# A gated linear recurrence and a feed-forward block on eight cores: first projection in plain float32, new order of the second group, less on GpSimd

## The chip, the cores and the metric

The kernel runs on one Trainium2 chip, on all 8 cores. Each core works on one of the 8 sequences of the batch and doesn't talk to the others. The metric is the time of one execution on the device in microseconds (us), that of the slowest core. Engines: PE is TensorE, DVE is VectorE, ACT is ScalarE, POOL is GpSimd, SP issues the transfers.

## The reference, cut to what matters

For one sequence x has 1024 tokens and 256 channels; H is 384, a convolution has 4 taps.

```
xn   = (x - mean) / sqrt(var + 1e-5)                 # over the channels
gate = xn Wg^T;  u = xn Wi^T                         # 256 -> 384
y    = causal depthwise convolution of u (4 taps) + conv_b
ig   = sigmoid(y lru_Wi^T + bi);  rg = sigmoid(y lru_Wg^T + bg)
alpha = exp(-8 softplus(lam) rg);  beta = sqrt(1 - alpha^2 + 1e-6)
h_t  = alpha_t h_(t-1) + beta_t ig_t y_t             # a recurrence over the tokens
attn = (gelu(gate) h) Wo^T                           # 384 -> 256
xr, xk = mu xn_t + (1 - mu) xn_(t-1), with mu_r and mu_k
ffn  = sigmoid(xr W_r^T) * (relu(xk W_k^T)^2 W_v^T)
out  = x + attn + ffn
```

## The kernel before, in words

Everything is kept with channels on the partitions: xt is the transposed xn (2 blocks of 128 channels), u, y, the gates, the decay alpha, hb and z have 3 blocks. The tokens are worked on in two groups, A and B, of 512; A is begun in two halves of 256. Each engine has one list of instructions, written out by hand, and they meet at semaphores, one per kind of result. So an instruction that waits holds up all that stand behind it on its engine.

TensorE makes two kinds of products. `full_product` (L309) takes float32 operands; k, r, v and the output (Wo) use it, and in the trace each such matmul of 512 columns shows as two instructions. `product` (L296) splits both operands into a rounded high part (fp32r) and the rest (low): high by high, low weight by high, high weight by low, three matmuls per block; u, gate (Wg), ig (lru_Wi) and rg (lru_Wg) use it. `gate_product_as_y_comes` (L410) makes the same product in the order in which the blocks of y come. High parts of weights are made by ScalarE (`round_weight`, L512), low parts by GpSimd (`split_weight`, L868). xt_hi comes from ScalarE, xt_lo from VectorE (`split_xt`, L693).

The order on TensorE (L487 to L508): 9 warm-up matmuls on the identity, transposes and u of A in halves, gate A, k A, r A, ig A, rg A (with the transposes of B behind its first block), u B, v A, gate B, k B, r B, rg B, v B, the first half of A's output, ig B, the second half, B's output. PSUM has three areas, psA and psB of three banks and psC of two; who may write next in one is what most of TensorE's waits say.

VectorE makes the statistics and xn (`statistics`, `variance`, `normalise`), the difference of neighbouring tokens (L699), `mix_k` and `mix_r`, the three later taps of the convolution (L728; the first comes with ScalarE's `take_u`, L537), the high and low parts of y, beta ig y, the scan over the tokens (L833, L853), receptance times v (L771), and the sums at the end. For group B it waits for rstd, which GpSimd makes with a power (L910). GpSimd also has the end of softplus (`softplus_end`, L881, 19 small steps in a chain), the sum of A's residual (L914), alpha squared for B (L917) and z for two of B's three blocks (L921).

ScalarE takes results out of PSUM, rounds, and makes gelu, tanh (for the sigmoids), exp and sqrt; each change of function set is a table load, put ahead by `preload_table`. For A it makes alpha and its square with two exponentials (L585, L588). W_v is halved on the way (L518), since a sigmoid is a half of tanh plus one.

SP issues the loads at once, x of A first, then Wi, the parameters, Wg, W_k, W_r, lru_Wi, lru_Wg, x of B, W_v, Wo; then the residual x_t once xn of a group is there, and five stores of the output.

Of the kernel before, what the change touches and what calls it, by code (L numbers as in the profile page):

```python
# [11 lines left out]
P = 128  # L12
T = 512
# [9 lines left out]
WARM_UP = 9  # L23
# [34 lines left out]
def hawk_rwkv_block(nc: bass.Bass, x: bass.AP, x_t: bass.AP, weights: bass.AP, params: bass.AP, out_t: bass.AP, D, H):  # L58
# [20 lines left out]
    with ExitStack() as ctx:  # L79
# [22 lines left out]
        oA_psum = psA  # L102
        oB_psum = [psA[:, 2, :], psB[:, 0, :]]
# [3 lines left out]
        w_lo = sb("w_lo", [P, STOTAL], F32R)  # L107
        par = sb("par", [P, PTOTAL])
# [4 lines left out]
        full_c = sb("full_c", [P, KH])  # L113
# [4 lines left out]
        table_probe = sb("table_probe", [P, 1 + 7])  # L118
# [25 lines left out]
        a2 = sb("a2", [P, KH, T])  # L144
        alpha = sb("alpha", [P, KH, T])
        z = [sb(f"z{g}", [P, KH, T]) for g in range(GROUPS)]

        w_full = sb("w_full", [P, FTOTAL])
# [7 lines left out]
        def full(name):  # L156
# [3 lines left out]
        raw = {"Wi": flat(hb[A], 0, WI), "Wg": flat(hb[A], WI, 2 * WI),  # L160
               "W_k": full("W_k"), "W_r": full("W_r"), "W_v": flat(z[B], 0, KD * D),
               "lru_Wi": flat(a2, 0, KH * H), "lru_Wg": flat(hb[B], 0, KH * H), "Wo": full("Wo")}
# [18 lines left out]
        def full_weight(name, k, a, b):  # L181
            n = WCOL[name][2]
            at = FCOL[name] + k * n
            return w_full[:, at + a:at + b]
# [10 lines left out]
        wv_halved = sem("wv_halved")  # L195
# [16 lines left out]
        XT_STEP = (0, KD, 2 * KD)  # L212
        xt_ready = sem("xt_ready")
        xt_hi_ready = sem("xt_hi_ready")
        xt_lo_ready = sem("xt_lo_ready")
        xt_taken = sem("xt_taken")
# [20 lines left out]
        a2_ready = sems("a2_ready", KH)  # L237
# [11 lines left out]
        v_taken = sem("v_taken")  # L249
        residA_added = sem("residA_added")  # L250
        residB_added = sem("residB_added")
# [9 lines left out]
        def _(sp_eng):  # L261
# [10 lines left out]
            for name in ("Wg", "W_k", "W_r", "lru_Wi", "lru_Wg"):  # L272
                load_weight(name)
# [18 lines left out]
        def _(pe):  # L292
            def mm(dst, lhs, rhs, start=False, stop=False):
                return nc.tensor.matmul(dst, lhs, rhs, start=start, stop=stop)  # L294

# [39 lines left out]
            def project_u_half(n, after_first=None):  # L335

                t = half_tokens[n]

                def passes(tile, rhs, k, start=False, stop=False):
                    for c in range(KH):  # L340
                        e = mm(psA[:, c, t], weight(tile, "Wi", k, c * P, (c + 1) * P), rhs[:, k, t],
                               start=start, stop=stop)
                        if stop and n == 1:
                            e.then_inc(u_ready[c], 1)

                if n == 0:
                    pe.wait_ge(w_hi_ready["Wi"], 1)
                for k in range(KD):
                    pe.wait_ge(xt_hi_ready, XT_STEP[n] + k + 1)
                    passes(w_hi, xt_hi, k, start=(k == 0))  # L350
                if n == 0:
                    pe.wait_ge(w_lo_ready["Wi"], 1)
                for k in range(KD):
                    passes(w_lo, xt_hi, k)
                if after_first:
                    after_first()
                pe.wait_ge(xt_lo_ready, n + 1)
                for k in range(KD):
                    passes(w_hi, xt_lo, k, stop=(k == KD - 1))

            def project_u(g):
                pe.wait_ge(xt_hi_ready, XT_STEP[2] + 1)
# [5 lines left out]
            def project_gate(g):  # L368
# [5 lines left out]
                for c in range(KH):  # L374
                    last = product(gate_psum[g][:, c, :], "Wg", c, xt_hi, xt_lo)
# [592 lines left out]
```

## Time and profile before

| | us |
|---|---|
| median of 3 runs (lowest, highest) | 93.02 (92.17, 93.08) |
| the profiled execution, own time | 92.44 |
| its span, first to last instruction of its slowest core (core 5) | 90.6 |
| spans of the eight cores | 88.4 to 90.6 |

The span is what the views of the trace show; the execution's own time has some 1.8 us around it. Times in the rows below are from the start of the span.

### The profile page before, as it was taken

The numbers are of one execution on the slowest core, as the hardware profiler recorded it, in microseconds if no ns is written. First come the engines' busy times: TensorE is split into PE (matmuls) and PEld (weight loads), VectorE is DVE, ScalarE is ACT, GpSimd is POOL, SyncE is SP. The second block draws the span as 40 slices with busy tenths as digits, with TensorE's granted clock in tenths as the row PEclk, the third lists the DMA queues.
The fourth block names the chain that finished last, engine by engine and source line by source line (L and its number), as shares of the span: only waits on it lengthen the run. The fifth ranks groups of instructions, "written<-read, shape, count | busy, mean of one in ns | idle before, by whom it ended". The sixth has DMA issues, their size and how long they took to land.

```text
span 90.6 us, 923 instructions; the slowest of 8 cores (88.4 to 90.6 us)
## 1 busy us (share of the span) xinstructions
PE 82.4 (91%) x304; PEld 56.4 (62%) x304; DVE 70.7 (78%) x104; ACT 53.7 (59%) x75; POOL 31.0 (34%) x40
## 2 busy tenths in 40 slices
PE   3974789999999999999999999999999999997950
PEld 3953579985446888888755864468854488642300
DVE  0285988999999997559703699999996976999960
ACT  6019245499494965493099999999029999400000
POOL 3004913800000498888800006900003850067000
PEclk9999555999999999999999999999999999999999
DMA  2999999800000000510000000000000000200035
GB/s 23 316 181 328 327 292 326 291 6 0 0 7 0 4 0 0 173 59 0 0 4 0 0 0 0 7 0 0 0 0 0 0 0 2 114 0 0 0 152 195
DMA packets 3140, 6.36 MB, mean 70 GB/s; under 512 B 448, under 2 KB 704, under 8 KB 3136
## 3 DMA queue, kind: packets, MB, share of 16 engines
q1 hardware_dynamic: 3136, 6.31, 22.5%
q8 instruction: 2, 0.03, 0.1%
q14 instruction: 2, 0.02, 0.1%
HBM read 5.26 MB, written 1.05 MB: 70 GB/s over the span
## 4 chain that ended last, share of the span: by engine, by line
DVE 42%; ACT 18%; POOL 13%; issue 9%; DMA 6%; PE 5%; POOLq 2%; SPq 1%; DVEq 0%; ACTq 0%
DVE y L734 14%; DMA hb<-weights 6%; POOL sp L886 5%; DVE xk L713 4%; ACT alpha L585 4%; ACT L599 3%; DVE xn L689 3%; DVE std L818 3%; DVE hb L833 3%; DVE y_hi L742 2%; DVE y_lo L746 2%; PE psA L294 2%; POOL sp L887 2%; ACT a L579 2%; PE psB L294 2%
## 5 line engine op out<-in xcount | busy, mean ns | idle before, releaser
L734 DVE SCALAR_TENSOR_TENSOR y<-u,par,y 128x512 f32<-128x512 f32 x18 | 14.7, 859 | 5.2 <-ACT y L542 5.2
L870 POOL TENSOR_TENSOR w_lo<-hb,w_hi 128x768 fp32r<-128x768 f32 (+1 forms) x3 | 6.3, 2102 | 19.3 <-ACT w_hi L514 19.2
L294 PE MATMUL psA<-z,w_full 128*128 128x512 f32 x18 | 8.6, 603 | 0.6 <-POOL z L921 0.6
L599 ACT ACT_TABLE_LOAD x6 | 7.7, 1283 | 0.8 <-PEq L960 0.7
L917 POOL TENSOR_TENSOR a<-alpha 128x512 f32<-128x512 f32 x3 | 4.1, 1366 | 11.0 <-ACT alpha L585 11.0
L294 PE MATMUL psC<-ksq,w_full 128*128 128x512 f32 x16 | 7.2, 592 | 0.0
L579 ACT ACTIVATE a<-psA,half_bg 128x512 f32<-128x512 f32 x6 | 3.9, 688 | 5.1 <-DVE hb L833 4.1
L914 POOL TENSOR_TENSOR acc<-acc,x_in 128x1024 f32<-128x1024 f32 x1 | 3.5, 3462 | 9.9 <-DVE acc L774 9.9
L294 PE MATMUL psB<-y_hi,w_hi 128*128 128x512 f32 x18 | 6.7, 435 | 0.0
L585 ACT ACTIVATE alpha<-a,half_c 128x512 f32<-128x512 f32 x6 | 4.8, 812 | 3.1 <-POOL full_c L893 3.1
L294 PEld LDWEIGHTS psA<-z,w_full 128*128 128x128 f32 x18 | 3.2, 189 | 5.1 <-issue 2.9
L294 PE MATMUL psA<-y_hi,w_hi 128*128 128x512 f32 x18 | 6.4, 418 | 0.0
L294 PE MATMUL psA<-xt_hi,w_hi 128*128 128x256 f32 (+1 forms) x18 | 5.2, 393 | 1.2 <-ACT xt_hi L530 1.2
L294 PE MATMUL psA<-y_hi,w_lo 128*128 128x512 f32 x18 | 5.9, 391 | 0.0
L294 PE MATMUL psA<-xt_hi,w_lo 128*128 128x256 f32 (+1 forms) x18 | 5.3, 406 | 0.6 <-POOL w_lo L870 0.6
L294 PE MATMUL psB<-y_hi,w_lo 128*128 128x512 f32 x18 | 5.9, 390 | 0.0
L689 DVE TENSOR_SCALAR xn<-x_in,mean_var,rstd 128x256 f32<-128x256 f32 x8 | 5.4, 732 | 0.6 <-POOL rstd L910 0.5
L853 DVE TENSOR_TENSOR_SCAN hb<-alpha,hb 128x512 f32<-128x512 f32 x3 | 5.6, 1874 | 0.1
L294 PE MATMUL psB<-ident 128*128 128x128 f32 x18 | 4.2, 430 | 1.5 <-POOL minus_half L899 1.5
L921 POOL TENSOR_TENSOR z<-z,hb 128x512 f32<-128x512 f32 x2 | 3.2, 1594 | 6.5 <-DVE hb L853 6.5
L673 DVE BATCH_NORM_STATS2 stats<-x_in 128x6 f32<-128x256 f32 x8 | 2.9, 416 | 3.1 <-DMA x_in<-x 3.1
L713 DVE SCALAR_TENSOR_TENSOR xk<-xr,par,xt 128x512 f32<-128x512 f32 x4 | 5.1, 1320 | 0.1
(112 smaller groups left out, 196.0 us busy)
## 6 DMA issues: line engine op xcount, KB each, us to landing
x_in<-x SPq DMA_DIRECT2D x4, 256.0 KB, 6.0
x_in<-x_t SPq DMA_DIRECT2D x2, 512.0 KB, 5.4
hb<-weights SPq DMA_DIRECT2D x2, 384.0 KB, 5.8
out_t<-acc SPq DMA_DIRECT2D x3, 256.0 KB, 2.1
a<-weights SPq DMA_DIRECT2D x1, 576.0 KB, 8.5
hb<-weights SPq DMA_DIRECT2D x1, 576.0 KB, 9.5
w_full<-weights SPq DMA_DIRECT2D x2, 256.0 KB, 6.8
w_full<-weights SPq DMA_DIRECT2D x1, 384.0 KB, 9.5
```

The costliest lines, as they stand in the source:

```text
L294: return nc.tensor.matmul(dst, lhs, rhs, start=start, stop=stop)
L579: nc.scalar.activation(a2[:, c, :], rg_psum[g][:, c, :], ACT.Tanh, scale=0.5, bias=half_bg[:, c:c + 1]).then_inc(rg_taken[c], 1)
L585: e = nc.scalar.activation(alpha[:, c, :], a2[:, c, :], ACT.Exp, scale=half_c[:, c:c + 1], bias=half_c[:, c:c + 1])
L599: nc.scalar.activation(table_probe[:, 1 + n:2 + n], table_probe[:, 0:1], function)
L689: e = V.tensor_scalar(xn[:, j, :], x_in[g][:, j, :], mean_var[:, j, 0:1], rstd[:, j:j + 1], ALU.subtract, ALU.mult)
L713: e = V.scalar_tensor_tensor(out=dst[:, k, :], in0=xr[:, k, :], scalar=pcol(mu, k), in1=xt[:, k, before], op0=ALU.mult, op1=ALU.add)
L734: V.scalar_tensor_tensor(out=y[:, c, :], in0=u[:, c, at:at + T], scalar=pcol("conv_w", c * TAPS + n), in1=y[:, c, :], op0=ALU.mult, op1=AL ...
L853: V.tensor_tensor_scan(hb[B][:, c, :], alpha[:, c, :], hb[B][:, c, :], hb[A][:, c, T - 1:T], ALU.mult, ALU.add).then_inc(hB_ready[c], 1)
L870: G.tensor_tensor(whole(w_lo, name), raw[name], whole(w_hi, name).bitcast(F32), ALU.subtract).then_inc(w_lo_ready[name], 1)
L886: after(G.tensor_scalar(sp[:, 6, :], sp[:, 6, :], 1.0 / (2 * n + 1), None, ALU.add))
L914: G.tensor_tensor(acc[A][:, :, :], acc[A][:, :, :], x_res[A], ALU.add).then_inc(residA_added, 1)
L917: G.tensor_tensor(a2[:, c, :], alpha[:, c, :], alpha[:, c, :], ALU.mult).then_inc(a2_ready[c], 1)
```

## The change

- Wi is used as it was loaded, in plain float32, for u of A (`project_u_half` reads xt itself, no high or low part). u of B stays split. xt of A is copied once in four pieces (`take_xt_half`); its high part is made later in one go for the gate.
- On TensorE k A and r A come before gate A; in group B the order is gate, rg, ig, then k, r, v; A's output comes whole, behind v B, then B's.
- The four weight splits go from GpSimd to VectorE (Wg, lru_Wi, lru_Wg between A's steps, Wi ahead of B's normalisation). alpha squared is ScalarE's Square for both groups; z of B is all VectorE's. GpSimd keeps softplus and rstd.
- (1 + tanh) times v is written back into v's PSUM, the output products add to it there, and `finish` scales by a half and adds x. W_v and beta are no longer halved.
- a2 and alpha have a tile per group; the raw weights lie elsewhere; W_k is loaded before Wg.
- One more warm-up matmul, and two behind the first transposes.

```diff
-WARM_UP = 9
+WARM_UP = 10
+KEEP_WARM = 2
...
-        gate_psum = [psB, psA]
+        gate_psum = [psA, psA]
-        r_psum = [psA[:, 0:KD, :], psC]
-        ig_psum = [psB, psB]
-        rg_psum = [psA, psA]
-        v_psum = [psC, psC]
+        r_psum = [psB, psA]
+        ig_psum = [psB, psA]
+        rg_psum = [psA, psB]
+        v_psum = [psC[:, :, :], psB[:, 0:KD, :]]
...
-            for name in ("Wg", "W_k", "W_r", "lru_Wi", "lru_Wg"):
+            for name in ("W_k", "Wg", "W_r", "lru_Wi", "lru_Wg"):
...
+            def project_u_half(n, k):
+
+                t = half_tokens[n]
+                pe.wait_ge(xt_taken, n * KD + k + 1)
                 for c in range(KH):
+                    e = mm(psA[:, c, t], full_weight("Wi", k, c * P, (c + 1) * P), xt[:, k, 1 + t.start:1 + t.stop],
+                           start=(k == 0), stop=(k == KD - 1))
...
             def project_gate(g):
                 if g == A:
                     pe.wait_ge(w_lo_ready["Wg"], 1)
-                    pe.wait_ge(xt_taken, 2)
+                    pe.wait_ge(xt_hi_ready, 1)
...
+            def project_out(g, ready):
+
+                K = WCOL["Wo"][1]
+                pe.wait_ge(rv_ready, g + 1)
...
+                        e = nc.tensor.matmul(v_psum[g][:, c, :], full_weight("Wo", k, c * P, (c + 1) * P),
+                                             z[g][:, k, :], start=False, stop=(k == K - 1), skip_group_check=True)
...
             transpose_half(0)
-            project_u_half(0, lambda: transpose_half(1))
-            project_u_half(1)
-            project_gate(A)
+            keep_warm(KEEP_WARM)
+            pe.wait_ge(w_loaded["Wi"], 16)
+            for k in range(KD):
+                project_u_half(0, k)
+            transpose_half(1)
+            for k in range(KD):
+                project_u_half(1, k)
             project_k(A)
             project_r(A)
+            project_gate(A)
             input_gate(A)
+            transpose_B()
             recurrence_gate(A)
-            project_u(B)
+            project_u_B()
             project_v(A)
             project_gate(B)
+            recurrence_gate(B)
+            input_gate(B)
             project_k(B)
             project_r(B)
-            recurrence_gate(B)
             project_v(B)
-            project_out_A(0)
-            input_gate(B)
-            project_out_A(1)
-            project_out_B()
+            project_out(A, oA_ready)
+            project_out(B, oB_ready)
```

The new list of ScalarE from the first u on, and that of VectorE for group A and the end:

```diff
+            preload_table(ACT.Exp, 1)
+            act.wait_ge(setup_dve, 1)
+            nc.scalar.activation(sp[:, 1, :], sp[:, 0, :], ACT.Exp).then_inc(setup_act, 1)
+            act.wait_ge(p_loaded, 16)
+            for c in range(KH):
+                take_u(A, c)
+            round_xt_A()
             round_weight("Wg")
+            square_k(A)
             round_weight("lru_Wi")
             tanh_receptance(A)
             round_weight("lru_Wg")
+            preload_table(ACT.Gelu, 2)
+            gelu_gate(A)
+            round_weight("Wi")
+            preload_table(ACT.Exp, 3)
...
+                tanh_input_gate(A, c)
+            take_xt_B()
...
+                tanh_recurrence_gate(A, c)
+                decay(A, c)
...
+                take_u(B, c)
+            square_alpha(A)
+            preload_table(ACT.Sqrt, 4)
+            beta(A, slice(0, KH)).then_inc(beta_ready, 1)
+            preload_table(ACT.Gelu, 5)
+            gelu_gate(B)
+            preload_table(ACT.Exp, 6)
...
+                tanh_recurrence_gate(B, c)
+                decay(B, c)
...
+            tanh_input_gate(B, 0)
+            square_alpha(B)
+            tanh_input_gate(B, 1)
+            tanh_input_gate(B, 2)
+            preload_table(ACT.Sqrt, 7)
...
+                beta(B, slice(c, c + 1)).then_inc(betaB_ready[c], 1)
             square_k(B)
+            preload_table(ACT.Exp, 8)
             tanh_receptance(B)
```

```diff
+            difference(XT_A, HT, HT)
             mix_k(A)
             mix_r(A)
-            convolve(A)
+            tap(A, 2, 0)
+            softplus_begin()
+            tap(A, 2, 1)
+            for n in (1, 0):
+                tap(A, n, 0)
+                tap(A, n, 1)
+            tap(A, 2, 2)
+            split_xt(A)
+            tap(A, 1, 2)
+            split_weight("Wg")
+            tap(A, 0, 2)
+            for c in range(KH):
+                high(A, c)
+            split_weight("lru_Wi")
+            for c in range(KH):
+                low(A, c)
+            split_weight("lru_Wg")
             statistics(2, B, every)
...
+            split_weight("Wi")
             normalise(2, B, every)
...
+                V.scalar_tensor_tensor(out=acc[g][:, c, t], in0=v_psum[g][:, c, t], scalar=0.5,
+                                       in1=x_res[g][:, c, t], op0=ALU.mult, op1=ALU.add).then_inc(ready, 1)
```

GpSimd's queue behind its memsets is then only this:

```diff
             pool.wait_ge(setup_pool, 4)
-            split_weight("Wi")
-            split_weight("Wg")
-            split_weight("lru_Wi")
-            split_weight("lru_Wg")
-
+            softplus_end()
             pool.wait_ge(std_ready, 3)
             G.tensor_tensor(rstd[:, :], std[:, :], minus_half[:, :], ALU.pow).then_inc(rstd_ready, 1)
```

## Rows read from the trace of the kernel before

**Rows 1.** The page, part 1: busy time and share by engine.

```profile
PE 82.4 (91%) x304; PEld 56.4 (62%) x304; DVE 70.7 (78%) x104; ACT 53.7 (59%) x75; POOL 31.0 (34%) x40
```

**Rows 2.** The cores' view: span of a core and its mean granted clock.

```profile
core 5: 90.6 us, clock 0.962
...
core 7: 89.4 us, clock 0.981
```

**Rows 3.** TensorE's timeline, core 5: start, length, instructions, idle before.

```profile
6.39 0.66 PE L322 MATMUL psC<-ident,xn 128*128 128x128 f32 x4 [0.67 <-DVE xn L689]
...
17.18 0.39 PE L294 MATMUL psB<-xt_hi,w_hi 128*128 128x512 f32 x1
...
21.38 3.60 PE L294 MATMUL psC<-xk,w_full 128*128 128x512 f32 x8
24.81 3.60 PE L294 MATMUL psA<-xr,w_full 128*128 128x512 f32 x8
...
34.39 0.39 PE L294 MATMUL psA<-y_hi,w_hi 128*128 128x512 f32 x1
...
41.45 0.39 PE L294 MATMUL psB<-xt_hi,w_hi 128*128 128x512 f32 x1
...
45.64 3.60 PE L294 MATMUL psC<-ksq,w_full 128*128 128x512 f32 x8
...
83.55 1.12 PE L294 MATMUL psA<-z,w_full 128*128 128x512 f32 x2 [0.65 <-POOL z L921]
```

**Rows 4.** Windows of core 5, then core 7: us, busy by engine, PEclk, DMA.

```profile
9.50:16.30 6.80, 6.11 (x27) 5.82 (x28) 6.16 (x10) 2.54 (x5) 3.40 (x3) 0.50 0.99 310
...
5.40:8.60 3.20, 0.77 (x5) 0.42 (x4) 1.57 (x6) 1.11 (x3) 0.12 (x1) 0.99 0.91 282
8.60:12.00 3.40, 3.25 (x14) 3.00 (x14) 3.15 (x5) 1.79 (x5) 2.57 (x2) 0.50 0.99 320
```

**Rows 5.** VectorE's timeline, core 5: the last line of it.

```profile
87.38 0.76 DVE L862 TENSOR_TENSOR acc<-psB,acc 128x256 f32<-128x256 f32 x2
```

**Rows 6.** VectorE's timeline, core 5: prices of its forms.

```profile
8.48 3.30 DVE L689 TENSOR_SCALAR xn<-x_in,mean_var,rstd 128x256 f32<-128x256 f32 x2
...
15.23 3.70 DVE L713 SCALAR_TENSOR_TENSOR xk<-xr,par,xt 128x512 f32<-128x512 f32 x2
18.86 1.40 DVE L713 SCALAR_TENSOR_TENSOR xr<-xr,par,xt 128x512 f32<-128x512 f32 x2
20.18 4.71 DVE L734 SCALAR_TENSOR_TENSOR y<-u,par,y 128x512 f32<-128x512 f32 x7
...
33.21 0.16 DVE L787 TENSOR_SCALAR sp<-sp 128x3 f32<-128x3 f32 x1
...
39.55 1.23 DVE L696 TENSOR_TENSOR xt_lo<-xt,xt_hi 128x1024 fp32r<-128x1024 f32 x1 [2.04 <-ACT xt L534]
```

**Rows 7.** GpSimd's timeline, core 5.

```profile
33.38 1.04 POOL L910 TENSOR_TENSOR rstd<-std,minus_half 128x4 f32<-128x4 f32 x1
...
39.73 1.13 POOL L886 TENSOR_SCALAR sp<-sp 128x3 f32<-128x3 f32 x1
```

**Rows 8.** ScalarE's timeline, core 5; the last line is core 7's.

```profile
6.95 0.84 ACT L514 ACTIVATE w_hi<-hb 128x768 fp32r<-128x768 f32 x1 [1.58 <-DMA hb<-weights]
7.70 0.36 ACT L530 ACTIVATE xt_hi<-psC 128x256 fp32r<-128x256 f32 x1
...
17.21 0.60 ACT L541 ACTIVATE u<-psA 128x512 f32<-128x512 f32 x1 [2.29 <-PE psA L294]
17.70 0.77 ACT L542 ACTIVATE y<-psA,par 128x512 f32<-128x512 f32 x1
...
7.49 0.84 ACT L514 ACTIVATE w_hi<-hb 128x768 fp32r<-128x768 f32 x1 [2.39 <-DMA hb<-weights]
```

**Rows 9.** Timelines of ScalarE and VectorE, core 5, late: betas and a scan.

```profile
72.83 1.94 ACT L594 ACTIVATE a<-a,beta_bias 128x512 f32<-128x512 f32 x3
...
77.72 1.28 DVE L853 TENSOR_TENSOR_SCAN hb<-alpha,hb 128x512 f32<-128x512 f32 x1
```

More of the change, by code:

```diff
@@ L158, in full @@
             return w_full[:, FCOL[name]:FCOL[name] + k * n]
-        raw = {"Wi": flat(hb[A], 0, WI), "Wg": flat(hb[A], WI, 2 * WI),
-               "W_k": full("W_k"), "W_r": full("W_r"), "W_v": flat(z[B], 0, KD * D),
-               "lru_Wi": flat(a2, 0, KH * H), "lru_Wg": flat(hb[B], 0, KH * H), "Wo": full("Wo")}
+        raw = {"Wi": flat(z[B], 0, WI), "Wg": flat(z[B], WI, 2 * WI),
+               "W_k": full("W_k"), "W_r": full("W_r"), "W_v": full("W_v"),
+               "lru_Wi": flat(a2[B], 0, KH * H), "lru_Wg": flat(hb[B], 0, KH * H), "Wo": full("Wo")}
         def whole(tile, name):
@@ L248, in hawk_rwkv_block @@
         v_ready = sem("v_ready")
[L249 to L251 removed]
+        rv_ready = sem("rv_ready")
         oA_ready = sem("oA_ready")
@@ L294, in mm, with keep_warm @@
                 return nc.tensor.matmul(dst, lhs, rhs, start=start, stop=stop)
+            def keep_warm(times):
+                for _ in range(times):
+                    mm(psB[:, 2, 0:P], ident[:, :], ident[:, :], start=True, stop=True)
             def product(dst, name, c, rhs_hi, rhs_lo, lo_sem=None, count=0):
@@ L333, in transpose_B, with project_u_B @@
                 last.then_inc(xt_ready, 1)
-            def project_u_half(n, after_first=None):
+            def project_u_half(n, k):
                 t = half_tokens[n]
[L339 to L362, printed above, removed]
-                for c in range(KH):
-                    pe.wait_ge(ig_taken[c], g)
-                    product(u_psum[g][:, c, :], "Wi", c, xt_hi, xt_lo, xt_lo_ready if c == 0 else None, 3
+                pe.wait_ge(xt_taken, n * KD + k + 1)
+                for c in range(KH):
+                    e = mm(psA[:, c, t], full_weight("Wi", k, c * P, (c + 1) * P), xt[:, k, 1 + t.start:1 + t.stop],
+                           start=(k == 0), stop=(k == KD - 1))
+                    if k == KD - 1 and n == 1:
+                        e.then_inc(u_ready[c], 1)
+            def project_u_B():
+                pe.wait_ge(w_lo_ready["Wi"], 1)
+                pe.wait_ge(xt_hi_ready, 2)
+                for c in range(KH):
+                    pe.wait_ge(ig_taken[c], 1)
+                    product(u_psum[B][:, c, :], "Wi", c, xt_hi, xt_lo, xt_lo_ready if c == 0 else None, 2
                             ).then_inc(u_ready[c], 1)
@@ L651, in _ @@
-            decay(B, KH - 1)
-            preload_table(ACT.Sqrt, 5)
-            for c in range(KH):
-                act.wait_ge(a2_ready[c], 1)
-                half_beta(slice(c, c + 1)).then_inc(betaB_ready[c], 1)
-            preload_table(ACT.Exp, 6)
-            tanh_input_gate(B)
         @block.vector
@@ L801, in _ @@
             normalise(1, A, second)
-            split_xt(0, half_tokens[0])
             dve.wait_ge(halo_ready, 2)
-            difference(0, half_tokens[0])
+            difference(KD, 0, HT)
             dve.wait_ge(p_loaded, 16)
@@ L866, in _ @@
             G = nc.gpsimd
-            def split_weight(name):
-                pool.wait_ge(w_hi_ready[name], 1)
-                G.tensor_tensor(whole(w_lo, name), raw[name], whole(w_hi, name).bitcast(F32), ALU.subtract
-                                ).then_inc(w_lo_ready[name], 1)
             steps = [4]
```

361 lines of the change are left out of this document (150 added, 211 removed).

## The prediction

> **What bounds the kernel now.** I read the shares of the engines first: TensorE is busy 91% of the span, the next is VectorE [rows 1]. The reader is to see there that only TensorE can be the bound over the whole, and that a share doesn't say where it is lost. The cores' view comes next: core 5, the slowest with 90.6 us, has a lower mean clock than core 7 with 89.4 [rows 2]. TensorE's timeline [rows 3] then shows three parts. Up to 17.18 us the first u is made in pieces, with waits for rounded copies and, over 6.8 us, at a granted clock of 0.50, the 1.2 GHz level [rows 4]; core 7 has only 3.4 us of it and 89.4 us. From 17.18 to about 82.7 us the blocks follow each other without a gap: TensorE is the bound. At the end it waits 0.65 us for GpSimd's z [rows 3], and 3.24 us pass from the start of VectorE's last pair (87.38) to the end of the span, most of it the last store [rows 5].
>
> The early part is slow for one more reason. While GpSimd works on a big tile, VectorE stands still: two normalisations took 3.30 us together and the two mix_k 3.70, where the same form for mix_r took 1.40 [rows 6]. GpSimd's split of weights goes to VectorE, so this cover-up of one engine by the other goes too: 3.30 - 1.35 and 3.70 - 1.32 are given back, but what they hold up (the second half of u) has TensorE's first half ahead of it anyway.
>
> **The price list,** from start to start on core 5, all at full clock. A plain float32 block of four products (k, r or v) is 24.81 - 21.38 = 3.43, so 0.857 for 512 columns. A split gate product of 27 matmuls is 34.39 - 24.81 - 3.43 = 6.15. A u or feed-gate product of 18 is 45.64 - 41.45 = 4.19. The transposes of B are 41.45 - 34.39 - 6.15 = 0.9 [rows 3].
>
> **The first u.** 36 rounded matmuls of 256 columns become 12 plain ones. No row has a plain one of 256 columns; half of 0.857 is 0.43, so 5.15 us for all. (From below: 256 rounded columns are 6.15 / 27 / 2 = 0.114, and the 36 that go were 4.1; from above, at half clock, 10.3.) I take 5.15, since the neighbouring rows scale with columns. What goes is the wait for w_hi and w_lo: Wi lands at 6.95 [rows 8], and the first copy of xt needs only the transposes (6.39 + 0.44) and 0.36 on ScalarE, 7.2. One more warm-up is two instructions, at 0.17 each by the four transposes of the same size in 0.66, and stays inside the 0.67 us for which TensorE waited there; KEEP_WARM's four come behind the transposes and take 0.11 to 0.17 each, to 7.3 or 7.5. So the first half runs from 7.3 to 9.9, its transposes to 10.3, ScalarE's copies of 0.36 to 10.95, and the second half ends at 13.3. Before: 17.18 on core 5, 15.3 on core 7.
>
> **Then W_k and W_r.** xk is due at 10.95 + 0.65 (difference) + 1.32 = 12.95, xr at 14.3. Both are there. k and r run 13.3 to 20.15. The two weights are not late: W_k is moved ahead of Wg on SP's queue, the same bytes.
>
> **The gate product of A is where it stops.** It needs the low part of Wg, which VectorE now makes, behind this list from 10.95 on: difference 0.65; mix_k and mix_r 2.64; eight taps of 0.66 (seven took 4.71) 5.3; four small ones of softplus, 0.16 busy and a wait for the last, 0.8; split_xt of 1024 columns 1.15; split of Wg, 768 columns, 0.92 by three quarters of 1.23 [rows 6]. Sum 11.5, with hand-offs 22.6. ScalarE is ahead of it: take_u costs 1.15 a channel [rows 8], so u is taken at 16.3 and Wg rounded by 18.1. TensorE thus stands idle from 20.15 to 22.6, 2.45 us. In the before it had no such stretch here.
>
> **From the gate of A to the end** the order changes, not the work: three products of 4.19, four of 6.15, the transposes 0.9, four plain blocks of 3.43 and twelve plain products of 0.857 for the output make 62.1 us, so 84.7. One wait comes in: the transposes of B are now ahead of the recurrence gate and are due at 33.1 (22.6 + 4.19 + 6.15 = 32.9). VectorE reaches B's statistics behind the splits of lru_Wi and lru_Wg (1.38 each) and three high and three low, std at about 30.6; then rstd on GpSimd 1.04 [rows 7], which may first have to let the split of Wi (0.9) pass, 32.5; four normalisations 1.35, 33.9, last transpose 34.1. Against 33.8 without a wait I take 0.25.
>
> The walk on TensorE then reads, as ends: gate A 26.8, ig A 32.9, transposes 34.1, rg A 40.2, u B 44.4, v A 47.8, gate B 52.0, rg B 58.2, ig B 64.3, k B 67.8, r B 71.2, v B 74.6, output A 79.8, output B 84.9. It holds if the other engines keep ahead:
> u B is taken by 45.8, 1.2 behind its last product; VectorE's nine taps of 0.66 start at 43.3 and go on with high and low to about 52.5, the highs being there at 51.5 for rg B at 52.0. Cover: none to spare, but the lows are asked for 4 us later. ScalarE has the last decay of B at 60.4, the squares and three input gates at 64.9, a table load, betas at 0.65 each [rows 9] to 68.1 and k's two squares at 70.1: v B wants them at 71.2, 1.1 to spare. VectorE follows with three times 0.67 for beta by y, three for the gated sum and three scans of 1.2 [rows 9], 74.2; rv B waits for v B, 76.0; three z of 0.66, 78.0, and output B wants them at 79.8. The new wait for rv_ready hangs on the same row of steps. Finish of A moves behind z and stays beside output B on TensorE.
>
> What is removed on GpSimd (z, squares, residual sum, splits), the second exponential on ScalarE and VectorE's residual sum of B cost TensorE nothing before but the z. What is added (squares of 1536 and one table load on ScalarE, four splits of 4.6 us in all and all of z on VectorE) is in the walk. Where a cover is gone, each us is a us. The five DMAs of the output are the same.
>
> Sum for core 5: 84.7 + 0.25 + 0.2 (hand-over to VectorE) + 3.24 = 88.4. Core 7 has Wi only at 7.49 [rows 8], 0.54 later; I add 0.4 for the slowest core: 88.8.
>
> **The clock.** On core 7 the first drop came at 8.6 us, after 0.77 us of busy TensorE in the 3.2 us before it, and stayed 3.4 us [rows 4]; core 5 had two such stretches. The early waits that led there are gone, but 2.45 idle us have come in at 20 us, and eight cores take the chance. I expect the slowest core to run one such stretch at half clock: +1.7, of which 0.25 is swallowed by the wait of the transposes, so 90.3. The bounds: nothing if no core falls, +2.8 if one falls twice (the second stretch has half of the idle in it).
>
> The Trainium skill ("TensorE: Matmul & The Clock Gate", What's actually happening) says that the throttled state is the default and that activity releases it. By that rule the four KEEP_WARM instructions buy the first half, and nothing is put into the later hole.
>
> The profiled execution took 92.44 for a span of 90.62, so 1.82 lie around it: 92.1. The median shown is 93.02, 0.6% above that execution; I leave my number at the execution's scale, 1.0% under the median. A measurement of this kernel tells about 1% from no change.
>
> **Rivals.**
> (a) No core falls in the hole: 88.8 + 1.8 = 90.6. For it: no fall after the 0.65 wait at the end. Against: core 5 and core 7 both fell in the first 10 us [rows 4], with shorter holes than this one.
> (b) Two stretches at half clock on one core: 90.3 + 1.1 = 91.4, 93.2. Core 5 did just that before.
> (c) Slower: rstd stands behind softplus_end on GpSimd's queue. Its 18 steps now start at 16, beside a VectorE that never rests. A step took 1.13 beside a 1.23 of VectorE [rows 7], so one step passes per VectorE instruction; eighteen such instructions end with the split of lru_Wg at 28.7, before std. If the steps average 1 us, the last ends at 34, rstd at 35.1, the transposes at 36.6: +2.5, 94.6. It decides from 31.5 on. The upper end, 1.2 each, is 99.
> (d) A step of GpSimd, once let in, holds up the next VectorE instruction. Nine steps of 0.2 before the split of Wg would be +1.8: 93.9 to 94. The rows are against it: split_xt beside a step of GpSimd took 1.23 [rows 6, 7], no more than two of 0.66 with their waits. The Trainium skill ("SBUF — State Buffer", Who interferes with whom) says that a VectorE instruction with two SBUF inputs and a GpSimd one exclude each other and that the issue order decides who waits. By that rule (d) is possible at each hand-over.
> (e) The start gives nothing, since the first half of u runs at 1.2 GHz: +2.5 on everything behind it, 93.1.
>
> **Chances.** Forecast (one fall) 0.38, at 92.1, own range 91.4 to 92.8; (a) 0.26; (b) 0.16; (c) 0.11; (d) 0.06; (e) 0.03. Half of the forecast's share counts as faster by over 1% (under 92.1), half as within. Faster 0.19 + 0.26 = 0.45; slower (above 93.95) (c), (d) and a bit of (b) 0.19; within 1% 0.36. Leaving 2 in 10 out, the range goes from just under (a), 90.2, to 94.1, past (b) and (d).
>
> **What would show it.** Right: u ready by 13.5 to 14; no VectorE form above its price before 22; TensorE idle for 2 to 2.5 us ahead of the first Wg matmul, released by VectorE's split; no gap from 35 us to the last matmul; a granted 0.50 for about 3.4 us after the hole. Wrong: a gap of over 0.5 us after 40 us, a transposes' wait of over 1 us (c), mixes or taps longer than 0.75 beside GpSimd's steps (d), or a hole under 1 us, which would put the time below 90.5.

## The result, and the profile after

The kernel after took 101.54 us (median of four, 101.4 to 102.05), the kernel before beside it 93.05 (92.17 to 93.18): 1.0945 times, 95% interval 1.087 to 1.102. It is slower, far above the range of 90.2 to 94.1. The profiled execution took 101.4 us with a span of 99.6. On three chips of the experiments, 11, 13 and 14, most executions, those of the kernel before too, have one die over 1% longer than the other at a lower granted clock, so times from there are medians of such executions and carry no verdict, only e1 excepted.

The page of the kernel after: the span, the shares, TensorE's row and the granted clock in 40 slices of 2.5 us, and the chain that ended last.

```profile
span 99.6 us, 897 instructions; the slowest of 8 cores (98.9 to 99.6 us)
...
PE 94.3 (95%) x298; PEld 63.3 (64%) x298; DVE 63.1 (63%) x108; ACT 56.9 (57%) x76; POOL 16.7 (17%) x29
...
PE   3999899999999999999999999999999999999960
...
PEclk9999988888888888888888888888888888888887
...
PE 77%; DVE 12%; DMA 6%; SPq 1%; ACT 1%; issue 0%; DVEq 0%
```

TensorE is busy 95% where it was 91% [rows 1], and the clock row turns from 9 to 8 in the sixth slice and stays there. The cores' view says that this is not one core's mishap: in before the clocks were 0.962 to 0.998 [rows 2].

```profile
core 4: 99.6 us, clock 0.834
...
die 0 (median of its cores): 99.2 us, clock 0.834
die 1 (median of its cores): 99.3 us, clock 0.834
```

The windows of core 4, TensorE alone, give the moment (PEclk is the granted share of 2.4 GHz):

```profile
core 4: us, PE busy (x), PEclk, DMA share, GB/s
5.00:8.00 3.00, 2.88 (x15) 1.00 0.82 205
8.00:11.00 3.00, 3.00 (x16) 1.00 0.92 317
11.00:12.00 1.00, 0.74 (x3) 1.00 0.95 346
12.00:13.00 1.00, 1.00 (x5) 0.82 0.99 295
13.00:20.00 7.00, 7.00 (x17) 0.81 0.73 257
20.00:30.00 10.00, 9.91 (x33) 0.81 0.01 2
30.00:60.00 30.00, 30.00 (x112) 0.81 0.06 18
60.00:97.00 37.00, 36.31 (x91) 0.81 0.06 21
```

A third level, 0.81 (1.95 GHz), stands between the two that the prediction counted with. In windows of 0.1 us it begins on the eight cores between 11.5 and 12.1 us and lasts to the end on all of them. The profile of before has no such stretch; it fell only to 0.50 [rows 4], and every product after 17 us ran at 1.00. What the level costs is read in TensorE's timeline of the same core:

```profile
7.71 2.86 PE L287 MATMUL psA<-xt,z 128*128 128x256 f32 x12
...
11.26 3.28 PE L287 MATMUL psA<-xt,z 128*128 128x256 f32 x12 [0.26 <-ACT xt L506]
14.36 4.38 PE L287 MATMUL psC<-xk,w_full 128*128 128x512 f32 x8
18.56 4.38 PE L287 MATMUL psB<-xr,w_full 128*128 128x512 f32 x8
23.02 0.55 PE L287 MATMUL psA<-xt_hi,w_hi 128*128 128x512 f32 x1
...
27.87 1.75 PE L287 MATMUL psB<-y_hi,w_hi 128*128 128x512 f32 x6
...
34.96 1.22 PE L328 MATMUL psC<-ident,xn 128*128 128x128 f32 x8
35.91 0.53 PE L287 MATMUL psA<-y_hi,w_hi 128*128 128x512 f32 x1
...
75.13 4.38 PE L287 MATMUL psA<-xr,w_full 128*128 128x512 f32 x8
79.33 4.38 PE L287 MATMUL psB<-ksq,w_full 128*128 128x512 f32 x8
83.53 6.47 PE L459 MATMUL psC<-z,w_full 128*128 128x512 f32 x12
89.83 6.48 PE L459 MATMUL psB<-z,w_full 128*128 128x512 f32 x12
```

From start to start a plain block now takes 79.33 - 75.13 = 4.20 us where it took 3.43 [rows 3], a split product of 27 takes 34.96 - 27.87 = 7.09 for 6.15, an output 6.30 for 5.14. From the first product of gate A (23.02) to the last of the output (about 96.2) lie 73.2 us; the prediction had 62.1 for the same work at full clock. These 11.1 us are more than the whole miss; what went the other way is told below.

### The profile page after: what moved, and what is told of

The parts are those of the page before. It is cut to its first block, busy times and chain, and to the rows that moved or that the text cites. A ratio compares the mean times of both kernels' runs of the same rounds, so it can differ in the third digit from the quotient of the medians.

```text
span 99.6 us, 897 instructions; the slowest of 8 cores (98.9 to 99.6 us)
## 1 busy us (share of the span) xinstructions
PE 94.3 (95%) x298; PEld 63.3 (64%) x298; DVE 63.1 (63%) x108; ACT 56.9 (57%) x76; POOL 16.7 (17%) x29
## 4 chain that ended last, share of the span: by engine, by line
PE 77%; DVE 12%; DMA 6%; SPq 1%; ACT 1%; issue 0%; DVEq 0%
PE psA L287 31%; PE psB L287 27%; PE psB L459 6%; PE psC L459 6%; DMA z<-weights 6%; DVE y L715 5%; PE psC L287 4%; DVE xk L696 1%; DVE xr L696 1%; DVE xt_lo L680 1%; PE psC L328 1%; DVE w_lo L673 1%; SPq L259 1%; DVE xr L689 1%; ACT xt L506 1%; DVE acc L745 0%
## 5 line engine op out<-in xcount | busy, mean ns | idle before, releaser
L579 ACT ACT_TABLE_LOAD x9 | 11.5, 1283 | 0.9 <-PEq L924 0.7
L866 POOL TENSOR_SCALAR sp<-sp 128x3 f32<-128x3 f32 x6 | 9.3, 1558 | 0.5
L287 PE MATMUL psA<-xt,z 128*128 128x256 f32 x24 | 6.1, 408 | 0.4 <-ACT xt L506 0.3
L459 PE MATMUL psB<-z,w_full 128*128 128x512 f32 x12 | 6.5, 699 | 0.0
L459 PE MATMUL psC<-z,w_full 128*128 128x512 f32 x12 | 6.5, 699 | 0.0
L287 PEld LDWEIGHTS psB<-ident 128*128 128x128 f32 x24 | 5.1, 323 | 1.5 <-POOL minus_half L878 1.5
L287 PE MATMUL psA<-xt_hi,w_hi 128*128 128x512 f32 x12 | 5.8, 484 | 0.1
L287 PE MATMUL psA<-y_lo,w_hi 128*128 128x512 f32 x18 | 5.7, 433 | 0.0
L287 PEld LDWEIGHTS psA<-xt,z 128*128 128x128 f32 x24 | 4.6, 200 | 1.4 <-ACT xt L506 0.5
L287 PE MATMUL psA<-xt_hi,w_lo 128*128 128x512 f32 x12 | 5.2, 433 | 0.0
L287 PE MATMUL psB<-y_lo,w_hi 128*128 128x512 f32 x18 | 5.1, 433 | 0.0
```

The costliest lines, as they stand in the source:

```text
L459: e = nc.tensor.matmul(v_psum[g][:, c, :], full_weight("Wo", k, c * P, (c + 1) * P), z[g][:, k, :], start=False, stop=(k == K - 1), skip_g ...
L579: nc.scalar.activation(table_probe[:, 1 + n:2 + n], table_probe[:, 0:1], function)
L866: after(G.tensor_scalar(sp[:, 6, :], sp[:, 6, :], 1.0 / (2 * n + 1), None, ALU.add))
```

## The experiments

A chip isn't chosen, and each group of kernels ran on one. They turned out to differ, so a time is compared only within its group, and the chip's number is given. Clocks at a given time are of cores in one profiled execution of each kernel; mean clocks of a core are there for every execution. "Zeros" are a tile of zeros in place of the weights that TensorE loads.

**Chip 14 (kernel before 94.1 us, 93.42 to 95.56).** Is it the warm-ups, or the plain u, or simply the absence of early holes?

```diff
-WARM_UP = 10
-KEEP_WARM = 2
+WARM_UP = 0        # e2: 9
+KEEP_WARM = 0
```

> The changed kernel without any warm-up matmul (0 and 0 in place of 10 and 2). After the change the granted clock falls from 1.00 to 0.81 on all eight cores between 11.5 and 12.1 us, in the second half of the plain float32 u, and stays there to the end. Theory W (all cores at the full level early and at once bring it): without the warm-ups the first half of u runs at 1.2 GHz, the cores reach 2.4 GHz at different moments, no 0.81 comes, mean clock above 0.95, span about 91. Theory F (the plain float32 u itself brings it): 0.81 again, perhaps some us later, span about 100. Theory D (the density of the whole stream, wherever it starts, brings it): 0.81 again, later than 12 us, span 98 to 101.

> The changed kernel with the 9 warm-up matmuls of before and no KEEP_WARM. Theory W in its narrow form (the extra warm-ups brought it): no 0.81, span about 90. Theories F and D: 0.81 from 12 us on as with them, span 99.

e1 94.92 us (94.53 to 95.89), 1.009 times before; e2 93.63 in one execution. Both had 0.81, but only in stretches: with no warm-up from 17.4 to 26.6 us on cores 0 to 3 and again from 74.3 us for 4 us, and from 20.7 to 36.1 on cores 4 to 7, two of which were at 0.50 for 3.4 us within it. With the 9 warm-ups of e2 it begins at 15.2 to 18.7 us. Without warm-ups the first half of u takes 5.34 us on core 4 for 2.86, which is about the difference. So the extra warm-ups are not needed for the level. Neither run had it from 12 us to the end, but the kernel after itself didn't run on this chip.

```diff
                 for k in range(KD):
-                    pe.wait_ge(xt_hi_ready, XT_STEP[n] + k + 1)
-                    passes(w_hi, xt_hi, k, start=(k == 0))
...
+                    passes(None, None, k, start=(k == 0), stop=(k == KD - 1))
```

> The kernel before with one edit: u of A as plain float32 from the loaded Wi and xt, the rest of its order, its warm-ups and GpSimd's work as they were. Theory F: 0.81 comes from about 12 to 14 us on all cores and the span is near 100. Theory W: the holes of before are still there (xt is copied only behind the rounding of Wi), most cores fall to 0.50 near 9 us, no 0.81, span 88 to 91. Theory D: no 0.81 either, since later stretches are as before.

> The kernel before with its rounded u, but 10 warm-ups and identity matmuls in the holes of the first 12 us (7 behind the first transposes, 3 ahead of the low passes, 2 ahead of the second transposes), which change no result. Theory W: with TensorE at the full level on all cores from 6 us on, 0.81 comes near 12 us although u is rounded; span near 99. Theory F: no 0.81, mean clock 0.99, span 87 to 90. Theory D: as before, no 0.81.

e3, the kernel before with only u of A plain (`passes` then reads the loaded Wi and xt), took 97.05 us (95.42 to 97.13) and fell to 0.81 at 23.7 to 24.2 us on one die, about 1 us into its k A, and once more at 60.7, in r B, until 68.9. e4, the kernel before with its early holes filled by matmuls on the identity, took 93.16 (92.57 to 93.29) and fell on one die from 17.9 to 19.4 us on, for some 7 us, in the rounded gate product ahead of its k A, and once more at 57.3, in r B. Beside e2, where the kernel after with fewer warm-ups fell on both dies of this chip from 15.2 us on, neither edit alone brings the whole of it: each fell on one die only. But e4 also says that rounded products are not safe from the level by their form. The kernel before itself has no kept trace here; in each of its seven executions the lowest mean clock of a core is 0.922 to 0.930, under the 0.962 of the profile of before, which leaves room for such stretches.

**Chip 11 (before 96.33 us, 95.38 to 96.77).**

> The changed kernel as it is, beside the others of this call. Theory R (long runs of plain float32 products, all cores at once, bring the granted clock to 0.81; rounded products let it come back): 0.81 begins between 11 and 20 us, inside u, k A and r A; the time is at or above that of the kernel before. Theory S (the 101.5 us belonged to one chip): 92 to 95 us here.

e5, the kernel after unchanged, took 94.62 us (94.37 to 94.97) here, less than the kernel before on this chip. Windows of core 5:

```profile
8.00:15.00 7.00, 6.74 (x31) 1.00 0.99 315
16.00:30.00 14.00, 13.14 (x39) 0.81 0.16 61
32.00:72.00 40.00, 40.00 (x160) 1.00 0.04 14
74.00:86.00 12.00, 12.00 (x24) 0.81 0.11 44
```

The same kernel falls twice, at 15.5 to 15.9 us in k A and at 72.6 to 73.3 us, 7 us into the closing k, r, v, output, output (20.6 us of plain products), and recovers in between, while the rounded gate products run. That named the suspect: plain float32 products in a row. e6 put gate A between u and k A.

```diff
             for k in range(KD):
                 project_u_half(1, k)
+            project_gate(A)
             project_k(A)
             project_r(A)
-            project_gate(A)
```

> The changed kernel with gate A ahead of k A and r A on TensorE, and with the high and low part of xt and of Wg made earlier on ScalarE and VectorE to match. Nothing else. It breaks the plain run u, k, r of 12 us into 5 and 7. Theory R: the first fall comes later than in the changed kernel, in k A or r A (18 to 25 us) or not at all, and the time is 1 to 8 us shorter. Theory D (a TensorE that is dense at full clock on all cores brings it, plain or not): the fall comes as early as there, near 12 us, and the time is the same within 1%.

The first fall moved from 15.7 to 27.3 us, just behind r A, and four cores had none of it, the mean clock rose from 0.971 to 0.983 on one die and from 0.938 to 0.945 on the other, yet the time was 97.3 (97.29 to 98.14). The order costs more than the clock gives: TensorE waits 2.10 us for the split of Wg ahead of the gate and 1.11 for tanh of r ahead of ig. e7 and e8 lengthen the kernel before by some 24 us of rounded or plain products behind ig A.

```diff
...
+            for _ in range(4):                      # e7; e8: 7 times full_product of W_r by xr
+                for c in range(KH):
+                    product(psA[:, c, :], "lru_Wg", c, y_hi, y_lo)
```

> The kernel before with the recurrence-gate product of A (27 rounded matmuls) made five times over instead of once, the result unchanged: 24.6 us more of rounded products behind ig A, TensorE without a gap. Theory R: no fall to 0.81 begins in that stretch, and one that was on is over within it. Theory D: it falls inside the stretch on at least one die and stays.

> The kernel before with the plain float32 product r A made seven more times into a free area at the same place (24 us more, the result unchanged). Theory R: the clock falls to 0.81 inside this stretch on both dies, within some 5 us of its start, and stays through most of it. Theory D: the same picture as with the rounded stretch.

e7 120.22 us, e8 123.24. No stretch at 0.81 begins in the added rounded products on any core. In the added plain ones it begins at 38.7 to 40.9 us on cores 0 to 3 and holds 4 us, and doesn't begin on cores 4 to 7, which had just left one of 15.2 us. So the plain run is the likelier place for the level to begin, but not every one brings it, and on cores 0 and 1 of e8 it first began at 19.1 and 19.4 us, in the rounded gate A.

Both kernels show one thing more. Up to 33 us they are the kernel before, unedited, and there e7 falls at 20.1 to 21.5 us, within 0.7 us of the end of gate A or in k A, and e8 at 19.1 to 25.2, on all eight cores. Both fall again at 83.7 to 86.4 us, in r B or within 1 us behind it. Windows of e7's core 4, the second of them in the added products:

```profile
22.00:34.00 12.00, 12.00 (x34) 0.81 0.01 2
36.00:58.00 22.00, 22.00 (x99) 1.00 0.09 25
```

So on this chip the kernel before has the level as well, with its u rounded. Its 96.33 us, beside 93.05 in the first measurement, likely hold this cost, and the ratio of 0.98 compares two kernels that both pay it.

**Chip 8 (before 92.83 us, 92.05 to 103.48).** This chip does what the first measurement showed. Of 13 executions of the kernel before, one took 103.48 us, with cores 2 and 3 at mean clocks of 0.814 and 0.804 and spans of 101.0 and 101.7; in the twelve others no core was under 0.958.

> The kernel after, unchanged, as the yardstick of this group and a third look at how far the level of 0.81 depends on the chip. If what held in the first measurement (0.81 from 12 us to the end on all eight cores, 101.5 us, 1.09 times before) is the rule, it comes again. If the chip decides how long the level lasts, as the second measurement suggests (94.6 us, 0.98 times before, 0.81 from 15.5 to 25 or 31 us and again from 73 us), the level begins again within a run of plain products, but ends while the rounded products run, and the time lies between 93.5 and 97.

> The kernel after with a tile of zeros in place of the weights in every plain float32 product (first u, k, r, v and both outputs), so the outputs of these products are zero; the instructions, their sizes and their order stay. If the level of 0.81 comes from the electrical load of the plain products, it doesn't come with zeros, or late and briefly: all cores near 1.00 and the span some 3 us below that of the unchanged kernel in this group. If the form of the instruction alone decides, the level begins at the same moments as in the unchanged kernel (within 1 us) and the time is the same within 1%.

```diff
         def full_weight(name, k, a, b):
             n = WCOL[name][2]
-            return raw[name][:, k * n + a:k * n + b]
+            return zero[:, :]
```

e9, unchanged: 101.33 us (101.07 to 101.48), 1.0915 [1.079, 1.104]; 0.81 from 14.5 to 15.1 us to the end on all cores. e10, zeros in every plain product: 92.26 us, 0.994 [0.989, 0.999]. Windows of e9's core 3, then of e10's core 1:

```profile
14.00:16.00 2.00, 2.00 (x5) 0.89 1.01 326
16.00:30.00 14.00, 13.26 (x40) 0.81 0.14 55
30.00:60.00 30.00, 30.00 (x112) 0.81 0.06 18
60.00:97.00 37.00, 36.05 (x90) 0.81 0.05 21
```

```profile
14.00:16.00 2.00, 2.00 (x6) 1.00 1.05 325
16.00:30.00 14.00, 11.96 (x44) 1.00 0.14 50
30.00:60.00 30.00, 29.19 (x124) 1.00 0.06 18
60.00:88.00 28.00, 26.07 (x73) 1.00 0.09 34
```

The same instructions, sizes and order; only the numbers are other. Without the level 9 us are gone, and the holes of the prediction come back: 2.04 us idle in 16 to 30. So neither the busy share nor the form of the instruction is enough for 0.81 here; it takes real numbers in the plain float32 products. No run put zeros into the rounded products instead. (With u of A zero, that group's gate products work on constants too; e15 below is free of this.)

> The kernel after with k and r of the second group made of three rounded passes each (24 passes at 0.228 us in place of 16 plain at 0.43 us, 1.4 us less), their splits on VectorE, and the first channel of the first group's output ahead of k. The closing run of plain products shrinks from 20.6 us to 11. If plain runs bring the level of 0.81 after about 7 us, the second stretch begins some 9 us later (about 82 us) or not at all, and the time falls by 1.4 us for the passes and 1 to 2 us for the clock: 3 to 5 us below the unchanged kernel (where the level lasts to the end on this chip, by the passes alone, 1.5 us). If the closing run isn't what brings the second stretch, it begins at 73 us as before and only 1.4 us or less is gained; VectorE's 6 us of added work can also make k of the second group late, and then less than that.

> The kernel after with one edit of the run before alone: the first channel of the first group's output (2.6 us of plain products) goes ahead of k of the second group. The closing run of plain products is as long as it was, only its order differs. By the theory of plain runs the second stretch at 0.81 begins at the same moment (within 1 us) and the time is the same within 0.5%; a gap ahead of the last output, where the first group's output covered rv and z of the second, may cost up to 1.2 us, as half of that cover is gone.

```diff
-            project_k(B)
+            project_out(A, oA_ready, [0])
+            project_k(B)          # e11: k B, r B in three rounded passes, split on VectorE
             project_r(B)
             project_v(B)
-            project_out(A, oA_ready)
+            project_out(A, oA_ready, [1])
```

e11 99.2 us (99.07 to 99.58), e12 101.42: the fewer passes give 2.1 us, the order nothing, and the level, begun at 15 us (on e12's cores 6 and 7 at 12), lasts through both. Shortening the late run is no cure on such a chip.

**Chip 7 (before 93.07 us, 92.5 to 94.14).** Which of the early plain products does it take?

```diff
-                    last = full_product(k_psum[g][:, c, :], "W_k", c, xk)
+                    last = full_product(k_psum[g][:, c, :], "W_k", c, xk, g == A)   # e15, r too; g == A: zeros
-                    e = mm(psA[:, c, t], full_weight("Wi", k, c * P, (c + 1) * P), xt[...
+                    e = mm(psA[:, c, t], zero[:, :], xt[...                                      # e16
```

> The kernel after with a tile of zeros for the weights in k A and r A alone (these two outputs are zero, and v A multiplies zeros). u A is plain on real numbers for 6 us, from 7.5 us on. If it takes u, k and r in a row to bring the level, the first stretch at 0.81 doesn't come, and the level is 1.00 until the closing run of plain products, 66 us on: it begins at about 73 us there and the time is 93 to 96 us. If u A alone is enough (on the first chip it fell at 11.5 to 12.1 us, ahead of k), it begins by 15 us as in the unchanged kernel, and the time is 99 to 101.5 us on a chip that holds it.

> The kernel after with a tile of zeros for the weights in u A alone (u of the first group is zero, and the gate products of that group multiply constants); k A and r A are plain on real numbers for 7 us, as in the kernel before. If the plain u on real numbers is what the change added to bring the level, it doesn't come before 66 us (the kernel before has the same 7 us of k and r and no fall on the first chip): 93 to 96 us. If k and r alone are enough once they stand early and close, it comes at 15 to 21 us and the time is 98 to 101 us on a chip that holds it.

e15 92.07 us, 0.988 [0.985, 0.991], no 0.81 on any core; e16 92.84 us, 0.996 [0.992, 1.000], 0.81 on six cores from 20.9 to 21.7 us on, as r A ends (20.9) or up to 0.7 us behind it, in the wait for the split of Wg: on four for 3.5 to 3.9 us, on core 3 to 36.8, on core 2 to 36.6 with 3.4 us at 0.50 in it. Windows of e15's core 1 and e16's core 3:

```profile
16.00:30.00 14.00, 11.96 (x42) 1.00 0.16 58
30.00:60.00 30.00, 29.18 (x124) 1.00 0.06 18
60.00:88.00 28.00, 26.71 (x75) 1.00 0.07 28
```

```profile
14.00:21.00 7.00, 7.00 (x19) 1.00 0.60 208
22.00:36.00 14.00, 12.52 (x50) 0.81 0.00 1
38.00:88.00 50.00, 49.55 (x168) 1.00 0.06 22
```

Here u alone doesn't bring it, k and r alone bring it late, and the closing 20.6 us, real in both, bring none. (The kernel after itself didn't run on this chip.) The version that follows from this cuts the early run by gate A without e6's waits: Wg is loaded first and rounded and split while the second half of xt is awaited, and r goes ahead of k so that ig finds its bank free. e14 is that alone, e13 has e11's rounded k B and r B as well.

```diff
-            project_k(A)
-            project_r(A)
             project_gate(A)
+            project_r(A)
+            project_k(A)
```

> A version meant to beat both kernels: the kernel after with gate A ahead of r A and k A, the rounding and the split of Wg and xt done while the second half of xt is awaited (so gate A follows u without the hole), r ahead of k (so that the next product finds its bank free), and k B, r B in rounded passes as in e11. The run of plain products at the start is cut into 6 us and 7 us with 4.2 us of rounded ones between, the closing one is 11 us. If long plain runs bring the level of 0.81, it comes late or not at all in the first half, and the span is 86 to 88 us, the time 88 to 91, 0.95 to 0.98 of the kernel before. If the level hangs on how dense TensorE is altogether and not on the plain runs, it comes by 15 to 20 us here too, and where the chip holds it to the end the time is 96 to 99 us.

> The same as e13 without the rounded k B and r B: the closing run is 20.6 us of plain products again. Where plain runs bring the level, it comes some 7 us into that run (about 70 us) and costs 2 to 4 us on top of the 1.4 us of TensorE work that e13 saves: 91 to 95 us. If it comes as early as in the kernel after, 98 to 100 us on a chip that holds it.

e14 91.14 us, 0.978 [0.973, 0.983]; e13 89.80 us, 0.964 [0.961, 0.967]. One execution of e13, a disturbed one of 139 us, is left out. Cores' view of e13 and TensorE's timeline of its core 3:

```profile
core 3: 88.0 us, clock 1.000
```

```profile
11.74 2.86 PE L291 MATMUL psA<-xt,z 128*128 128x256 f32 x12 [0.60 <-ACT xt L521]
15.25 0.47 PE L291 MATMUL psA<-xt_hi,w_hi 128*128 128x512 f32 x1 [0.65 <-ACT y L541]
...
19.52 3.60 PE L291 MATMUL psB<-xr,w_full 128*128 128x512 f32 x8
22.95 3.60 PE L291 MATMUL psC<-xk,w_full 128*128 128x512 f32 x8
```

The hole ahead of gate A is 0.65 us, and nothing falls while TensorE works, to 0.81 or to 0.50, in e14's closing 20.6 us neither, where its expectation had the level. As e16 fell on this chip with u of zeros, the order is the likelier reason, but the kernel after isn't there to show it. **Chip 13 (before 96.35 us, 95.09 to 99.59)** sets it beside the kernel after.

> The kernel after, unchanged, beside the version that beat the kernel before. On three chips seen it took 101.3 to 101.5 us (0.81 to the end) or 94.6 us (0.81 in two stretches). Expected again one of the two, and 0.81 to begin between 11 and 16 us, in the run of plain u, k and r.

> The kernel of e13 once more, now with the kernel after beside it on the same chip. If the order of the runs and not the chip kept the level away in e13, all cores show 1.00 here as well, at 89 to 91 us, 10 to 12% below the kernel after where that one holds the level. If e13 only met a chip on which the level doesn't come, the level comes here once the kernel after shows it too: 92 us or more.

e17, the kernel after: 94.46 us (94.21 to 94.6), 0.81 from 15.4 to 16.0 us and again from 72.6 to 73.4, as on chip 11. e18: 91.17, 91.42 and 91.74 us, and one disturbed execution of 97.34, which is the profiled one; in it cores 4 to 7 show 0.81 for 4 to 6 us, from 20 or 26 us on, two of them again from 65.9, and six cores are at 0.95 or 0.85 else, as in no other run. The three others have mean clocks of 0.963 to 0.990, where the kernel after has 0.931 to 0.972. So the level comes here too, against the first theory, but takes less. The time is 3.0 us under the kernel after (91.42 by the three; 2.8 under its fastest, 94.21) and 4.9 under the median of before. Not all of that is the clock: between e14 and e13 the rounded k B and r B were worth 1.3 us at 1.00, so some 1.7 us are left for the order, an estimate, as e14's kernel didn't run here.

## Why the prediction was wrong, step by step

**The step that failed** is the price list "all at full clock", taken over for everything from the gate of A to the end (62.1 us), and with it the section on the clock, which knew 1.00 and 0.50 and priced only a fall in the hole. It measured 73.2. Per form: a plain block 4.20 for 3.43, a product of 27 matmuls 7.09 for 6.15, of 18 4.73 for 4.19. Before gave no warning in its rows, since its 7 us of plain k and r ran at 1.00. The change puts 6 us of plain u ahead of them; e10 shows on a chip that holds the level that it goes, and 9 us with it, when the plain products multiply zeros, and e15 that none comes on chip 7 with k A and r A of zeros. No rival had it, and the range left it out. What in the change tips a chip like 8 isn't shown: no run there had the new order with a rounded u, or the old order with a plain one, and on chip 11 the kernel before falls without either.

The Trainium skill ("TensorE: Matmul & The Clock Gate", Seeing it yourself) tells of a limiter that takes a die to 13/16 of the clock once three of its cores run dense matmuls, and adds that zeroed inputs run unthrottled. The level and the zeros agree with the runs here (0.8125; e10). That dense work on all cores is enough does not: the kernel before, in the first measurement, is as dense for 66 us at 1.00, and none of the 24 us of rounded products added in e7 began a stretch, though gate products of e4 and e8 did.

**The first u** was near: the halves take 2.86 us at 1.00, the second ending at 14.3 instead of 13.3, since 2.3 us of it ran at 0.81 and Wi came 0.4 later; on chip 8, where the fall came later, k A begins at 13.71 (e9).

**k, r, then the hole.** VectorE's list was right: it began at 11.51 for 10.95, and its split of Wg ended at 22.97 for 22.6:

```profile
20.21 1.22 DVE L680 TENSOR_TENSOR xt_lo<-xt,xt_hi 128x1024 fp32r<-128x1024 f32 x1
...
22.02 0.95 DVE L673 TENSOR_TENSOR w_lo<-z,w_hi 128x768 fp32r<-128x768 f32 x1
...
33.90 1.39 DVE L667 TENSOR_SCALAR xn<-x_in,mean_var,rstd 128x256 f32<-128x256 f32 x4 [2.12 <-POOL rstd L885]
```

The hole of 2.45 us was swallowed, as k and r took 8.4 us and ended at 22.7: a throttled engine waits less. At full clock it is there (2.04 us in e10). So is the fall to 0.50 behind it that the forecast held for likeliest: 3.4 us on four cores of e10, from 22.6 to 24.4 us on. In after there was neither, which is why 11.1 us of slower products became 9.3 above the forecast of 92.1: 88.4 + 11.1 + 0.4 (gate A starts at 23.0) - 0.25 (the transposes' wait) is 99.65, measured 99.6.

**The mixes and normalisations** without GpSimd's big tiles took 1.42 and 0.73 for pairs, for 3.70 and 3.30 before [rows 6]: right. **Rivals (c) and (d):** rstd ran at 32.82, behind all of softplus_end, and VectorE waited 2.12 us for it. It was there at 33.86, between the forecast's 32.5 and the 35.1 of (c). TensorE reached the transposes only at 34.96 and lost nothing. The reason given in (c), one GpSimd step per VectorE instruction, didn't hold: one step lasted 5.96 us, over eight of them, and the later ones ran quickly. No VectorE form was above its price, against (d). **The covers of B** held: no gap on TensorE after 23 us, and at full clock, in e10, none after the transposes.

With the clock held, the number was right: the kernel after with zeros took 92.26 and 92.07 us (e10, e15) against 92.1 forecast, on chips whose kernel before took 92.8 and 93.1. Part of that is luck, as e10's cores show. The four without a fall to 0.50 in the hole have spans of 89.3 to 89.7, above the 88.8 of rival (a), one reason being that TensorE waits 0.81 us for the transposes, three times the 0.25 of the forecast (core 1):

```profile
33.84 1.32 PE L330 MATMUL psC<-ident,xn 128*128 128x128 f32 x8 [0.81 <-DVE xn L670]
```

The four with such a fall have 89.7 to 90.0, against 90.3. Gate A takes 1.6 us more on them, as forecast (1.7), but this wait swallows most of it. The base was too low and the price of the fall too high, and the two nearly cancel.

What stays open: why chips differ (0.81 to the end on chip 8 and in the first measurement, for 4 to 15 us a time on 11, 13 and 14); why the level begins at 11.5 to 12.1 us in the first measurement and at 14.5 to 15.1 in e9, when e12, on the chip of e9, had both (cores 6 and 7 at 11.8 and 12.0, the others at 14.8 to 16.2); which part of the change tips a chip that holds the level; and whether e13 stays at full clock on a chip like 8, where it didn't run.

## What to carry to other kernels

A kernel whose TensorE is dense on all cores needs a line for a level of 0.81 in its range, and a change that puts plain float32 products side by side should be asked for it even if the profile of before shows none; at 11 us in 62 it outweighs every other term here. Breaking such a run with rounded products, if the order costs no wait, went with 1.00 on chip 7 and with a higher clock than the kernel after on chip 13, worth some 1.7 us there by estimate. On a chip that holds the level to the end it wasn't tried. The two kernels must be compared on more than one chip, as the one before can meet the level too. And an ablation with zeros tells such a cause apart from the schedule, but for the same reason never gives the time of the real kernel.

## What the runs showed of the hardware that was not expected

- The same kernel took 1.09 times the kernel before on two measurements and 0.98 on two others (94.62 to 96.33, 94.46 to 96.35). Chips hold the level for different times: mostly 15.1 to 15.2 us on one die of chips 11, 13 and 14, 4 to 10 us on the other, to the end on chip 8. And on chip 11 the kernel before meets it too (e7, e8).
- It begins on the two cores of a pair (0 and 1, 2 and 3, and so on) 0.2 us apart in every profile that has it. The pairs of a die are often together, but were up to 6 us apart (e8: 19.1 and 25.0), and one execution of e9's kernel had cores 6 and 7 at 0.981 and 1.000 and the six others at 0.84.
- At 0.81 a plain block takes 1.22 times as long (4.20 us for 3.43), a rounded product of 27 only 1.15 times (7.09 for 6.15).
- A single step of GpSimd on 3 columns took 5.96 us beside VectorE's casts and splits, where the same form takes 0.23 once VectorE is at its statistics (from 28.90), in e10 as in the kernel after:

```profile
23.11 5.96 POOL L866 TENSOR_SCALAR sp<-sp 128x3 f32<-128x3 f32 x1
...
29.43 0.23 POOL L866 TENSOR_SCALAR sp<-sp 128x3 f32<-128x3 f32 x1
```
